# Zero products in more of TensorE's waits, an attention's carry ahead of the exponential's end, and one fold unit moved, in a twelve-layer network

**Profile.** The page is one execution under the profiler, slowest core; times in us unless marked ns, Lnnn a source line. Parts: engine busy times, 40 slices in busy tenths (PEclk is TensorE's granted clock), DMA queues, the critical chain, the costliest instruction groups (busy, mean ns, idle before and its releaser), DMA issues.

```text
span 338.0 us, 4866 instructions; the slowest of 8 cores (324.4 to 338.0 us)
## 1 busy us (share of the span) xinstructions
PE 300.2 (89%) x1836; PEld 202.6 (60%) x1844; DVE 160.4 (47%) x383; ACT 117.4 (35%) x278; POOL 40.6 (12%) x57
## 2 busy tenths in 40 slices
PE   4879589999999698899999999897999988998973
PEld 2565368796676334574566576585677776776621
DVE  3387713388762656233151322413886224735475
ACT  2027222125762451231434233242322234840321
POOL 1254992000001100000000000001000000002010
PEclk9699969999999589858999999999799998999999
DMA  5999985159301879816877716740489700000000
GB/s 133 311 327 203 249 269 201 30 116 281 94 2 30 286 191 334 286 54 188 291 228 276 252 72 177 279 163 2 133 242 263 250 0 0 3 0 2 0 3 16
DMA packets 20144, 52.68 MB, mean 156 GB/s; under 512 B 3414, under 2 KB 5816, under 8 KB 19512
## 3 DMA queue, kind: packets, MB, share of 16 engines
q1 hardware_dynamic: 19816, 52.00, 50.8%
q10 hardware_dynamic: 304, 0.36, 0.6%
HBM read 52.22 MB, written 0.13 MB: 155 GB/s over the span
## 4 chain that ended last, share of the span: by engine, by line
PE 71%; DVE 9%; SPq 6%; DMA 6%; ACT 3%; issue 3%; POOL 1%; DVEq 0%; ACTq 0%
PE PS L449 28%; PE PS L1399 8%; DMA ring_fold<-in_x1down 6%; SPq L90 5%; PE PS L857 3%; PE PS L1051 2%; PE PS L1057 2%; PE PS L981 2%; PE PS L944 2%; PE PS L1037 2%; PE PS L1392 2%; PE PS L813 2%; PE PS L1261 2%; PE PS L346 1%; PE PS L1865 1%
## 5 line engine op out<-in xcount | busy, mean ns | idle before, releaser
L449 PE MATMUL PS<-ring_stream,xnT 128*128 128x352 f32 (+1 forms) x136 | 55.9, 557 | 0.0
L449 PEld LDWEIGHTS PS<-ring_stream,xnT 128*128 128x128 f32 x136 | 27.2, 203 | 20.3 <-issue 14.4
L152 POOL TENSOR_TENSOR ln_rstd<-ln_var_eps,consts 128x1 f32<-128x1 f32 x13 | 7.2, 550 | 222.2 <-DVE ln_var_eps L133 189.3
L1399 PE MATMUL PS<-ring_stream,at_PT 128*128 128x256 f32 (+1 forms) x118 | 28.0, 379 | 0.0
L1517 DVE SCALAR_TENSOR_TENSOR f_h<-PS,f_p,f_sg 128x176 f32<-128x176 f32 (+1 forms) x24 | 11.7, 515 | 34.1 <-PE PS L449 34.0
L1865 PE MATMUL PS<-zeros 128*128 128x512 bf16 x69 | 20.3, 402 | 3.1 <-DVE zeros L2080 1.2
L1399 PEld LDWEIGHTS PS<-ring_stream,at_PT 128*128 128x128 f32 (+1 forms) x118 | 21.3, 190 | 2.3
L1436 ACT ACTIVATE f_sg<-PS 128x352 f32<-128x352 f32 (+1 forms) x17 | 8.9, 526 | 34.0 <-PE PS L449 30.2
L128 DVE BATCH_NORM_STATS2 ln_stats<-PS 128x6 f32<-128x256 f32 x10 | 4.3, 432 | 30.4 <-PE PS L1057 12.6
L1172 DVE TENSOR_REDUCE la_nmx<-PS 128x2 f32<-128x514 f32 x16 | 11.1, 692 | 11.5 <-PE PS L981 11.5
L1443 ACT ACTIVATE at_PT<-PS 128x256 f32<-128x256 f32 (+1 forms) x17 | 8.2, 484 | 21.8 <-PE PS L1392 21.8
(11 more groups left out here) (315 smaller groups left out, 561.9 us busy)
## 6 DMA issues: line engine op xcount, KB each, us to landing
ring_stream<-in_f1stream SPq DMA_DIRECT2D x24, 512.0 KB, 4.9
ring_stream<-in_f2stream SPq DMA_DIRECT2D x18, 352.0 KB, 4.9
ring_stream<-in_x1wide SPq DMA_DIRECT2D x8, 448.0 KB, 4.4
ring_stream<-in_f2stream SPq DMA_DIRECT2D x9, 384.0 KB, 5.1
ring_fold<-in_x1down SPq DMA_DIRECT2D x4, 640.0 KB, 15.8
ring_fold<-in_x3down SPq DMA_DIRECT2D x8, 320.0 KB, 6.7
ring_wide<-in_x3wide SPq DMA_DIRECT2D x8, 320.0 KB, 7.7
ring_fold<-in_x3narrow SPq DMA_DIRECT2D x8, 288.0 KB, 7.9
```

The costliest lines, as they stand in the source:

```text
L449: mm = pe.matmul(out, lhsT, rhs, start=(n == 0), stop=(n == len(pairs) - 1))
L1399: mm = pe.matmul(self.total, self.hT[0:cw, n % 2, i, :], w[0:cw, i * D:(i + 1) * D], start=False, stop=(n == self.N - 1 and i == len(self. ...
```

**Timings so far.**

| | before |
|---|---|
| median of 3 runs | 339.99 us (339.79 to 342.31) |
| profiled execution, its own time | 339.79 us |
| profiled execution, span of its slowest core (core 2) | 338.0 us |
| spans of the eight cores | 324.4 to 338.0 us |
| mean granted TensorE clock, core 2, and range of the cores | 0.934 (0.934 to 0.973) |
| busy TensorE, VectorE, ScalarE, GpSimd | 300.2, 160.4, 117.4, 40.6 us |

**Task.**

```python
x = x + L0_xattn(ln(x), ctx[:, :32])   # x0: attention on a 64-wide latent context
x = x + L0_attn(ln(x))                 # a0: gated linear recurrence
x = x + L0_ffn(ln(x))                  # f0: Hadamard-rotated gated FFN
x = x + L1_xattn(ln(x), ctx)           # x1: latent attention, 16 heads, 257 keys
x = x + L1_attn(ln(x))                 # s1: pairwise similarity picks 3 keys; a1: attention, 32 heads of 2
x = x + L1_ffn(ln(x))                  # f1: 8 experts of width 512, top-p 0.9
x = x + L2_xattn(ln(x), ctx[:, :32])   # x2: as x0
x = x + L2_attn(ln(x))                 # m2: recurrence with a normed memory
x = x + L2_ffn(ln(x))                  # f2: 16 experts of width 176, top 6, and a shared one
x = x + L3_xattn(ln(x), ctx)           # x3: latent attention
x = x + L3_attn(ln(x))                 # a3: causal attention with grouped keys
x = x + L3_ffn(ln(x))                  # q3: 8-bit activations, ternary weights

def attn(q, k, v):                     # the form of x0, a1, x2 and a3
    s = q @ k.T / sqrt(HD) + mask
    return softmax(s) @ v @ Wo + bias

h = silu(rot(x) @ gate.T) * (rot(x) @ up.T) @ down.T     # f0, rot: signs and a Hadamard transform
```

**Modification.** Zero products are added: in the waits of the four attentions (`idle`, and four more places in the second, `r == 1`), in the layer norms of s1, f2 and x3, after s1's norm and keys, in m2, and in q3. The layer norm of x1 loses its two first groups. In every attention the carry and the bias products now stand ahead of the wait for the exponential. The fold unit that stood inside f0, between the scaled input's Hadamard product and the gate and up products (on ScalarE behind the copy of the input), now stands at the start of x1. SyncE's order of loads is made from the order of these calls; nothing of it lies between the old and the new place but f0's own tiles, which are booked at the start of f0.

```diff
@@ -195,7 +195,7 @@
         self.g, self.r, self.group, self.NH, self.HD, self.w, self.kv = g, r, group, heads, hd, w, kv
         self.hmask, self.mask, self.bias = hmask, mask, bias or {}
         self.own = kv is None
-        self.idle = {2: (4, 1, 2), 3: (3, 1, 2)}.get(r, (0, 0, 0))
+        self.idle = ((1, 3, 2), (1, 5, 1), (3, 3, 2), (2, 3, 2))[r]
         self.KR, self.KC = (P, 2) if self.own else (DC, 1)
         self.A = heads * hd
         self.FC = max(1, self.A // P)
@@ -310,6 +310,8 @@
             self.values_tensor(pe, (0,))
         if not self.late:
             self.mask_tensor(pe)
+        if r == 1:
+            g.warm(pe, 1, 2)
         pe.wait_ge(s["q_kept"], r + 1)
         W = self.HPC * S
         for m in range(FC):
@@ -331,17 +333,24 @@
             pe.wait_ge(s["v_spread"], 2 * r + 2)
         if not self.own:
             g.fill_tensor(pe, self.group + ".scores")
+        pe.wait_ge(s["shifted"], r + 1)
+        g.carry(pe, self.total, self.kept, self.resid)
+        if "v" in bias:
+            pe.matmul(self.total, bias["v"][0:R, 0:1].to_broadcast([R, P]), w["o"][0:R, 0, :], start=False, stop=False)
+        if "o" in bias:
+            pe.matmul(self.total, g.ones[0:1, 0:P], bias["o"][0:1, :], start=False, stop=False)
         g.warm(pe, self.idle[0], 0)
         pe.wait_ge(s["exped"], r + 1)
         for c in range(self.TC):
             mm = pe.transpose(self.psT[:, c * P:(c + 1) * P], self.sc[:, c * P:(c + 1) * P], g.ident)
         mm.then_inc(s["turned"], 1)
-        g.carry(pe, self.total, self.kept, self.resid)
         g.warm(pe, self.idle[1], 0)
         pe.wait_ge(s["p_kept"], r + 1)
         pe.wait_ge(s["v_spread"], 2 * r + 2)
         V = 4 * self.HD
         for b in range(BT):
+            if b == 2 and r == 1:
+                g.warm(pe, 2, 0)
             for c in range(self.TC):
                 mm = pe.matmul(g.PS[b * S:(b + 1) * S, 5, c * V:(c + 1) * V], self.PT[:, c, b * S:(b + 1) * S],
                                self.Vbd[:, b, c * V:(c + 1) * V], start=True, stop=True)
@@ -353,10 +362,8 @@
         for m in range(FC):
             mm = pe.transpose(g.PS[0:R, 0, m * P:(m + 1) * P], self.ao[:, m * R:(m + 1) * R], g.ident)
         mm.then_inc(s["o_turned"], 1)
-        if "v" in bias:
-            pe.matmul(self.total, bias["v"][0:R, 0:1].to_broadcast([R, P]), w["o"][0:R, 0, :], start=False, stop=False)
-        if "o" in bias:
-            pe.matmul(self.total, g.ones[0:1, 0:P], bias["o"][0:1, :], start=False, stop=False)
+        if r == 1:
+            g.warm(pe, 1, 2)
         pe.wait_ge(s["o_kept"], r + 1)
         for m in range(FC):
             mm = pe.matmul(self.total, self.aoT[:, m, :], w["o"][0:R, m, :], start=False, stop=(m == FC - 1))
@@ -664,7 +671,6 @@
                             [(self.signed[:, c + half * c, :], g.xnT[:, c, :]) for c in range(2)])
         mm.then_inc(s["turned"], 1)
         g.carry(pe, self.total, self.kept)
-        g.fill_tensor(pe, "f0.products")
         pe.wait_ge(s["kept"], 5)
 
         def down(j):
@@ -698,7 +704,6 @@
         a.wait_ge(s["turned"], 5)
         a.activation(self.hx[:, :, :].rearrange("p c n -> p (c n)"), g.PS[:, 4, 0:D], ACT.Copy,
                      scale=1.0 / (16.0 * self.SC)).then_inc(s["kept"], 1)
-        g.fill_scalar(a, "f0.products")
         a.wait_ge(s["scaled"], 2)
         for j in range(self.J):
             a.wait_ge(s["gate"], j + 1)
@@ -904,7 +909,7 @@
     def __init__(self, g, r, fold, rope):
         self.g, self.r, self.rope, self.fold = g, r, rope, fold
         self.Qm, self.Dm, self.slot = fold.Qm, fold.Dm, {}
-        self.s, self.ln = g.la, LayerNorm(g, counts=(2, 2, 2, 0) if rope is not None else None)
+        self.s, self.ln = g.la, LayerNorm(g, counts=(0, 0, 2) if rope is not None else (2, 2, 2))
         self.q0, self.NQ = (0, 4) if r == 0 else (4, 2)
         self.kept, self.total = g.adds, g.PS[:, 0, 0:D]
         g.adds += 1
@@ -912,6 +917,8 @@
 
     def tensor(self, pe):
         g, s, U, V = self.g, self.s, 8 * self.r, 4 * self.r
+        if self.rope is not None:
+            g.fill_tensor(pe, "x1.norm")
         self.ln.tensor(pe)
         if self.rope is None:
             g.fill_tensor(pe, "x3.start", "late")
@@ -1082,6 +1089,8 @@
         g, s, U, V = self.g, self.s, 8 * self.r, 4 * self.r
         if self.rope is None:
             g.preload(a, ACT.Exp)
+        else:
+            g.fill_scalar(a, "x1.norm")
         self.ln.scalar(a)
         if self.rope is None:
             g.fill_scalar(a, "x3.start", "late")
@@ -1233,7 +1242,7 @@
         self.sim, self.left, self.top = g.at_aoT[:, 0, 0:S], g.at_aoT[:, 0, S:2 * S], g.at_aoT[:, 0, 2 * S:2 * S + 8]
         self.s = sems(g.nc, "s1", "h_product h_kept pairs relu middle middle_kept last sim_kept ranked spread")
         self.lna = LayerNorm(g, keep=self.x0, turn=False)
-        self.lnb = LayerNorm(g, src=(self.x0[:, :], (g.ln["normed"], self.lna.k + 1), False), affine=g.w["s1vec"])
+        self.lnb = LayerNorm(g, src=(self.x0[:, :], (g.ln["normed"], self.lna.k + 1), False), affine=g.w["s1vec"], counts=(0, 0, 4))
 
     def gpsimd(self, p):
         g = self.g
@@ -1250,6 +1259,7 @@
         g.feed.wait(pe, "s1")
         g.fill_tensor(pe, "s1.start")
         self.lnb.tensor(pe)
+        g.warm(pe, 3, 2)
         self.lnb.wait(pe)
         accumulate(pe, g.PS[:, 0, 0:P], [(g.w["s1w1"][:, c, :], g.xnT[:, c, :]) for c in range(2)]).then_inc(s["h_product"], 1)
 
@@ -1269,6 +1279,7 @@
                       start=(b == 0), stop=(b == BT - 1)).then_inc(s["last"], 1)
 
         g.a1.keys_tensor(pe)
+        g.warm(pe, 6, 2)
         middle(0)
         pe.wait_ge(s["spread"], 1)
         for b in range(1, BT):
@@ -1348,7 +1359,7 @@
         self.g, self.r, self.name, self.base, self.N, self.width, self.spans = g, r, name, base, groups, width, spans
         self.E, self.router, self.top_p, self.top_k = E, router, top_p, top_k
         self.chunks = [(c, min(P, width - c)) for c in range(0, width, P)]
-        self.s, self.ln = g.ex, LayerNorm(g)
+        self.s, self.ln = g.ex, LayerNorm(g, counts=(0, 2, 1) if name == "f2" else None)
         self.p = g.scratch(name + "_p", [P, E])
         self.mx, self.ex = g.scratch(name + "_mx", [P, 1]), g.scratch(name + "_ex", [P, E])
         self.cmp, self.eq = [g.scratch(name + n, [P, E, E]) for n in ("_cmp", "_eq")]
@@ -1567,7 +1578,7 @@
         for m in range(2):
             mm = pe.matmul(g.PS[:, 0, 2 * m:2 * m + 2], self.IG[:, m, :], g.headmean, start=True, stop=True)
         mm.then_inc(s["meaned"], 1)
-        g.warm(pe, 3, 1)
+        g.warm(pe, 5, 1)
         pe.wait_ge(s["rooted"], 1)
         for h in range(4):
             at, m = h % 2 * 64, h // 2
@@ -1576,6 +1587,7 @@
         mm.then_inc(s["meaned"], 1)
         g.warm(pe, 2, 1)
         g.carry(pe, self.total, self.kept)
+        g.warm(pe, 2, 1)
         pe.wait_ge(s["halved"], 1)
         pe.wait_ge(s["hidden"], 1)
         for c in range(2):
@@ -1721,7 +1733,7 @@
         pe.wait_ge(s["squares"], 1)
         g.warm(pe, 3, 6)
         pe.wait_ge(s["h_chain"], 2)
-        g.warm(pe, 3, 6)
+        g.warm(pe, 6, 6)
         pe.wait_ge(s["quantised"], 1)
         for c in range(2):
             mm = pe.transpose(psQ[:, c * P:(c + 1) * P], self.hq[:, c * P:(c + 1) * P], g.identb[:, :])
@@ -1825,7 +1837,7 @@
 
 
 
-FILL = {"a0.gates": ("x1", 0, 1), "a0.scan": ("x1", 1, 2), "f0.products": ("x1", 2, 3), "x1.start": ("x1", 3, 4),
+FILL = {"a0.gates": ("x1", 0, 1), "a0.scan": ("x1", 1, 2), "x1.norm": ("x1", 2, 3), "x1.start": ("x1", 3, 4),
         "s1.start": ("x3", 0, 2), "a1.scores": ("x3", 2, 3), "f1.start": ("x3", 3, 4), "x2.start": ("x3", 4, 5),
         "x2.scores": ("x3", 5, 6), "m2.start": ("x3", 6, 7), "m2.gates": ("x3", 7, 8), "f2.start": ("x3", 8, 9),
         "x3.start": ("x3", 9, 10)}
```

**Estimate beforehand.** TensorE carries most of the last-ending chain, so its waits and lower-clock time are lost directly. From 340.0 us, minus 5.5 (first fold), minus 6 (clock), plus 0.5 (extra zero products) gives 329 us, 8 times in 10 between 320 and 336.

**After the run.** The edit saved 3.4% of the run time.

| | before | after |
|---|---|---|
| median of all executions | 339.79 us (13) | 332.37 us (12) |
| lowest and highest | 336.53, 362.96 us | 326.25, 333.81 us |
| ratio | | 0.966, 95% interval 0.961 to 0.971 |
| profiled execution, its own time | 339.79 us | 332.40 us |
| span of its slowest core | 338.0 us (core 2) | 330.6 us (core 6) |

The kernel is faster: by 3.4% by the ratio, by 2.2% by the medians of all executions (quotient 0.978). The ratio leaves out executions over 1.5% above the kernel's fastest, eight of the twelve of the changed kernel; what sets those eight apart turned out to be part of the story, so both figures are given for each run.

A forecast was written before the change was run, and what follows sets the result against it.

The forecast's parts named there:

- The Hadamard stage: First fold's third weight tile: wait, its products and slow gate and up products gain up to 7.3 us; 5.5 counted.
- the wait for the scaled copy: First fold's stage: the scaled copy, estimated at 0.5 us, is still waited for after the change.
- The slowest of eight cores: Caveat on the clock gains: the slowest core counts, so a dip that only some cores lose pays less.
- The second attention's dip: Stretch from 141 to 155 us, into the first experts: about 5 us gained if the clock holds.
- the clock terms: Gains from zero products holding TensorE's clock, bias products included: sum 8.8 us, two thirds counted, 6.
- The smaller dips: Clock dips ahead of the last experts and of the last latent attention: worth about 1.5 us together.
- The similarity stage: Gains about 1.5 us if the clock holds, since VectorE and ScalarE pace it.
- The early carry and biases: Bias products (1.21 us for one pair) leave the path behind the last transpose: worth 0.8 us.
- the extra zero products of the first, third and last attention: Added zero products in these three attentions should cost about 0.5 us.

**Why the prediction was right in its range and wrong in terms.**

The prediction was 329 us, range 320 to 336, faster. Measured: 332.4 us as the median of all executions against 339.8 before, a ratio of 0.966. The forecast gain was 11 us, the median's is 7.4. The 329 us itself lies between two kinds of execution and was met by none: of sixteen executions of the changed kernel, twelve and four more on another chip, four took 326.3 to 327.8 us and twelve 330.4 to 334.2. That the sum came within 1% is in part luck, as the terms erred both ways.

**Main cause.** The kernel before waited inside the Hadamard stage for a weight tile of the latent attention's fold, which landed late on some cores: in the profiled execution the wait was 3.72 and 4.05 us on two of the eight, 1.70 and 1.86 on two more and nothing on four. Moving those products behind the stage takes 6.6 us from the slowest core (22.67 to 16.03 us for that step), and with this move alone the kernel takes 332.9 us, against 332.4 with the whole change and 339.7 before. With everything but this move it takes 335.2. So the zero products and the early carries by themselves bring 4.5 us, and on top of the move only 0.6 of the median. They take more off the best execution, 331.9 to 326.3 us, since they pay only in executions in which the clock holds on all eight cores; the ratio of 0.966 rests on four executions, and three of them are of that kind.

**The Hadamard stage: right mechanism, sized too small.** The prediction saw three parts in one core's trace (a wait of 3.72 us, 1.97 us of fold products, 1.6 us of slow clock), 7.3 us at most, and counted 5.5. It was 6.6: the wait for the scaled copy hid behind the carry (the gate products start 0.64 us after the carry's start, in place of 6.2), and the fold's products, now ahead of the next layer norm, cost half a microsecond there (4.04 to 4.58 us from the last down products to the first query product, though four zero products left this norm with the same edit). With twelve zero products put into the wait and the unit left in place, the clock held, the products shrank by 2.5 us on a core with a late tile, and the kernel still took 338.0 us: the wait and the unit's own place were the larger part. In the 3.72 us of idleness the granted clock went from its upper to its lower level, 2.4 to 1.2 GHz: it was 1.00 of full speed from 40 to 42 us and 0.51 from 42 to 44, on the slowest core of the kernel before. The Trainium skill, "TensorE: Matmul & The Clock Gate", section "HAM oscillation — how this bites in real kernels", describes the same: a wait for a transfer lets the clock fall, and the next products start slow. The trace agrees, with 3.66 us for sixteen products behind the wait and 2.05 without it.

**The slowest of eight cores.** The prediction named it as a caveat and then summed one core's terms. Before, the cores lay at 324.4 to 338.0 us, and for four of them the move was worth 0.4 us, since their tile was there in time. The fastest core went from 324.4 to 322.5 us, the slowest from 338.0 to 330.6.

**The second attention's dip: right in size where the clock held.** The prediction put 5 us on the stretch from that attention's end into the first experts. From its projection to the end of the experts it went from 61.8 to 56.8 us on the cores on which the clock held, and to 62.4 on the one on which it did not. Without the zero products in this attention, six to eight cores ran at a mean clock of 0.975 or less in each of ten executions, and the kernel took 333.2 us; with them it was zero to four cores in the sixteen executions. In four of the sixteen it was no core, and those took 326.3 to 327.8 us; the other twelve took 330.4 to 334.2. To count two thirds of the clock terms, 6 us of 8.8, was the step that failed: the result is not a share but a draw, close to nothing from this dip in three executions of four and some 5 us in the fourth. That only profiled executions show where the clock fell, and the others its mean over a core, is the limit of this count. Eight more zero products cost 1.9 us in the attention and left no core with so low a mean clock in three executions, 329.3, 329.4 and 332.6 us; in a fourth, of 370.2 us, one die ran at mean clocks of 0.82 to 0.89.

**The smaller dips.** Ahead of the last experts and the last latent attention the prediction counted 1.5 us; that stretch went from 62.9 to 60.3 us on three of the cores, 2.5 us, by 0.9 on a fourth, and not at all on the other four, which had no dip there before. The similarity stage gave 1.2 us on the slowest core where 1.5 was forecast, and 0.1 to 1.5 on the eight.

**The early carry and biases: gained in the second attention, lost in the last.** The prediction took 0.8 us off for bias products that leave the path behind the last transpose. In the second attention that was about right. TensorE had waited there for the exponential, by 1.68 us on every core. Before, and after:

```profile
133.23 1.10 PE L857 MATMUL PS<-fold_E,ring_wide 128*128 128x64 f32 x8
136.01 1.07 PE L337 MATMUL PS<-consts,at_sc 128*128 128x128 f32 x8 [1.68 <-ACT at_sc L381]
```

```profile
127.63 0.67 PE L1870 MATMUL PS<-X,consts 128*128 128x256 f32 x2
...
129.91 0.39 PE L1877 MATMUL PS<-zeros 128*128 128x512 bf16 x1
130.14 1.04 PE L345 MATMUL PS<-consts,at_sc 128*128 128x128 f32 x8
```

Carries, biases and a zero product, 2.5 us, now fill that wait and overrun it by 0.8. Without this attention's zero products, and with carry and biases early, the stretch from the scores to the projection took 12.5 us on the four cores whose clock held so far, against 13.4 before on the slowest core: 0.9 us gained, in part because its biases had run at the lower clock; on the core of before whose clock held longest it was 12.9. With the zero products it takes 13.4 again. The prediction priced the extra zero products of the first, third and last attention at 0.5 us and those of the second at nothing; ten of them stand in this stretch and cost the 0.9 us.

In the first attention no cost shows beyond the spread between cores: the Hadamard stage began at 36.9 to 39.6 us before and at 37.4 to 39.4 after. In the third attention and the recurrence behind it nothing was gained or lost, 31.7 us before and after from its queries to the first expert product. In the last attention the change is a plain loss of 0.9 us (11.6 to 12.5), on every core. TensorE's timeline from the values' end there, before:

```profile
314.99 0.59 PE L1865 MATMUL PS<-zeros 128*128 128x512 bf16 x2
315.42 0.60 PE L337 MATMUL PS<-consts,at_sc 128*128 128x128 f32 x4
315.86 0.60 PE L1858 MATMUL PS<-X,consts 128*128 128x256 f32 x2
...
319.06 0.69 PE L359 MATMUL PS<-w_a3bo,consts 1*128 1x256 f32 x2
319.68 1.13 PE L362 MATMUL PS<-w_a3o,at_aoT 128*128 128x256 f32 x4
```

and after:

```profile
306.10 0.59 PE L1870 MATMUL PS<-X,consts 128*128 128x256 f32 x2
306.62 0.69 PE L341 MATMUL PS<-w_a3bo,consts 1*128 1x256 f32 x2
307.25 0.61 PE L1877 MATMUL PS<-zeros 128*128 128x512 bf16 x2
307.69 0.60 PE L345 MATMUL PS<-consts,at_sc 128*128 128x128 f32 x4
...
311.87 1.13 PE L369 MATMUL PS<-w_a3o,at_aoT 128*128 128x256 f32 x4 [0.47 <-ACT at_aoT L392]
```

Before, the transposes began 0.43 us after the zero products, with no wait behind them: there was next to no idle time left to fill. After, carry, bias and two zero products stand there, 1.59 us to the transposes. The bias products used to fill the wait for the copy, 0.47 us of which is now idle, and two more zero products took the carry's old place. Putting these products back in the last attention alone was not tried, so the split of this loss is read from the rows and not shown by a run.

**What stays open.** Why the fold's tile lands late on some cores was not looked into. Why the clock falls on one to four cores and not on the others, with the same instructions in the same order, no run shows. The Trainium skill, "TensorE: Matmul & The Clock Gate", section "What's actually happening", holds that the clock's watch does not start anew with the kernel, so that the same kernel meets it in another phase each time. The varying cores agree with that, but nothing here measured the phase.

**What to carry to other kernels.**

Read the stage in question on every core before summing: a wait on a load differs from core to core, and only what the slowest one pays counts; moving the consumer of the late tile to a place where it has landed took 6.8 us off the median without any faster instruction. Zero products hold TensorE's clock only if the margin suffices on all cores, so count the cores that dip over many executions and not the mean of one. Before moving products ahead of a wait, look whether TensorE waits there at all, and how long: 2.5 us of products in a wait of 1.68 us lengthen the step, and where there was no wait all of them do.

**What the runs showed of the hardware.**

TensorE's clock fell on a core that was busy 7.90 of 8 us by the profile (128 to 136 us): its last 3 us ahead of the fall held 64 value products of 8 columns each, one transpose and a few zero products. Being busy by the trace did not keep the clock up.

Beside the two levels there was a third granted value, 0.81, for over 100 us at a time, from the end of the Hadamard stage into the first experts. Products took longer by it: from the latent attention's first query product to its projection 45.6 us in place of 39.2. On one chip 14 of 16 executions, of the kernel before too, had cores with spans over 345 us and mean clocks under 0.92; on the others 6 of 99 executions took over 355 us, though all kernels keep eight cores busy alike. The Trainium skill, "TensorE: Matmul & The Clock Gate", section "Seeing it yourself", tells of a limiter at 13/16 of the clock that takes a whole die once three of its cores run dense products. The value agrees, 0.81; the extent does not: in one execution cores 4 and 5 were granted 0.81 from 100 to 200 us while cores 6 and 7 of the same die had 1.00, with mean clocks of 0.894 and 0.903 against 1.000 and 0.993.
